# A graph network kernel: short VectorE operations through PSUM, two small steps on GpSimd, centred score weights, other orders

### What is the reference?

```python
e = leaky_relu(asrc[:, :, None, :] + adst[:, None, :, :], 0.2)
e = where(mask[..., None], e, NEG_INF)
out = einsum('bsdh,bshf->bdhf', softmax(e, axis=1), xl)
...
for l in range(3):
    si = x @ attn_w[l, :d]
    sj = x @ attn_w[l, d:]
    scores = si[:, :, None] + sj[:, None, :] + attn_b[l]
    attn = softmax(where(mask, leaky(scores), -inf), axis=-1)
    h = layernorm(x + einsum('bij,bjd->bid', attn, x), g1[l], beta1[l])
    x = layernorm(h + gelu(h @ W1[l] + b1[l]) @ W2[l] + b2[l], g2[l], beta2[l])
...
scores = einsum('bmj,bnj->bmn', h @ attn, h)          # the dot layer
x_out = einsum('bmn,bnd->bmd', softmax(where(adj == 0, -inf, scores)), h)
```

### Which lines change?

The shift of an attention was three operations of 128x4 from SBUF to SBUF; it becomes four of 128x1 that write the PSUM bank of `arow` and one that reads it. The dot layer's shift goes from three operations in SBUF to two, by way of PSUM. For these the score columns are scaled by 0.2 instead of 0.8, and the exponential gets a scale of 4, so the third score column falls away. The negated mean of a layer norm is made by GpSimd, ahead of its other operations. The score weights of the attention layers 1 and 2 have their mean taken off beforehand, so the correction by the mean falls away, and the remaining scaling and addition (`score`) are done by GpSimd. `ORDER` and `BEHIND` of all four engines are others. The diff, cut:

```diff
-STEEP = 1.0 - SLOPE
-FLAT = SLOPE / STEEP
+STEEP = (1.0 - SLOPE) / SLOPE
...
-BEHIND = {"PE": 2, "DVE": 1, "ACT": 1, "POOL": 24}
+BEHIND = {"PE": 7, "DVE": 5, "ACT": 2, "POOL": 5}
 ORDER = {
...
@@ gpsimd
                     if name == "moments":
                         c = norm_c[u]
                         pool.wait_ge(S["moments"][u], done(g, "moments", n))
-                        at = pool.tensor_tensor(c[:, 0, :], mv[u][:, :, 1], c_eps[:, :], ALU.add)
-                        link(at)
+                        pool.tensor_tensor(c[:, 2, :], mv[u][:, :, 0], c_neg1[:, :], ALU.mult)
+                        link(pool.tensor_tensor(c[:, 0, :], mv[u][:, :, 1], c_eps[:, :], ALU.add))
                         link(pool.tensor_tensor(c[:, 1, :], c[:, 0, :], c_half[:, :], ALU.pow))
                         pool.tensor_tensor(c[:, 3, :], c[:, 2, :], c[:, 1, :], ALU.mult).then_inc(S["rstd"][u], 1)
...
+                    elif name == "score" and 0 < n < LAYERS:
+                        both = [P, 2, T]
+                        pool.wait_ge(S["raw"][u], done(g, "raw", n))
+                        pool.wait_ge(S["rstd"][u], done(g, "rstd", ("a", 2 * n - 1)))
+                        link(pool.tensor_tensor(ab2[u][:, :, :], raw[u][:, :, :],
+                                                norm_c[u][:, 1, :].unsqueeze(1).broadcast_to(both), ALU.mult))
+                        pool.tensor_tensor(ab2[u][:, :, :], ab2[u][:, :, :], sc_b[:, n - 1, :, :],
+                                           ALU.add).then_inc(S["cols"][u], 1)
                     elif name == "scaled":
...
@@ scalar
-                            act.activation(z, z, ACT.Exp, bias=a_flat(u, n)[:, t:t + 1]).then_inc(S["exp"][u], 1)
+                            act.activation(z, z, ACT.Exp, bias=a_cols(u, n)[:, t:t + 1],
+                                           scale=STEEP).then_inc(S["exp"][u], 1)
...
@@ tensor
                     elif name == "weights":
-                        pe.wait_ge(S["shift"][u], done(g, "shift", n))
-                        spread(("mrow", n), cols[u][:, n % 2, 2, :])
+                        after(("arow", n))
+                        spread(("mrow", n), cols[u][:, n % 2, 1, :])
...
@@ vector
+                        fold(dve.tensor_scalar(w, w, mean, None, ALU.subtract))
...
                     elif name == "moments":
...
-                        link(ins)
-                        dve.tensor_scalar(norm_c[u][:, 2, :], mv[u][:, :, 0], -1.0, None,
-                                          ALU.mult).then_inc(S["moments"][u], 1)
+                        ins.then_inc(S["moments"][u], 1)
...
                     elif name == "score":
...
-                            dve.wait_ge(S["moments"][u], done(g, "moments", ("a", 2 * n - 1)))
-                            link(dve.tensor_tensor(r[:, 1, :, :], sc_g[:, n - 1, :, :],
-                                                   norm_c[u][:, 2, :].unsqueeze(1).broadcast_to(both), ALU.mult))
-                            link(dve.tensor_tensor(r[:, 0, :, :], r[:, 0, :, :], r[:, 1, :, :], ALU.add))
-                            dve.wait_ge(S["rstd"][u], done(g, "rstd", ("a", 2 * n - 1)))
-                            link(dve.tensor_tensor(r[:, 0, :, :], r[:, 0, :, :],
-                                                   norm_c[u][:, 1, :].unsqueeze(1).broadcast_to(both), ALU.mult))
-                            dve.tensor_tensor(ab2[u][:, 0:2, :], r[:, 0, :, :], sc_b[:, n - 1, :, :],
-                                              ALU.add).then_inc(S["cols"][u], 1)
+                            ins.then_inc(S["raw"][u], 1)
                     elif name == "max":
...
-                        ins.then_inc(freed(u, key), 1)
-                        dve.wait_ge(freed(u, key), readout(g, key))
-                        if ATT_L1 < n < ATT_L2:
-                            dve.tensor_scalar(ab2[u][:, 2, :], ab2[u][:, 0, :], FLAT, None, ALU.mult)
-                        dve.tensor_scalar(c[:, 1, :], c[:, 0, :], FLAT, None, ALU.mult)
-                        link(dve.tensor_tensor(c[:, 0, :], c[:, 0, :], b_cols(u, n), ALU.add))
-                        dve.scalar_tensor_tensor(out=c[:, 2, :], in0=c[:, 0, :], scalar=0.0, in1=c[:, 1, :],
-                                                 op0=ALU.max, op1=ALU.add).then_inc(S["shift"][u], 1)
+                        link(ins)
+                        w = bank(u, key)[:, 0:T]
+                        for t in range(T):
+                            ins = dve.tensor_scalar(w[:, t:t + 1], c[:, 0, t:t + 1], b_cols(u, n)[:, t:t + 1], 0.0,
+                                                    ALU.add, ALU.max)
+                        link(ins)
+                        dve.scalar_tensor_tensor(out=c[:, 1, :], in0=c[:, 0, :], scalar=1.0 / STEEP, in1=w,
+                                                 op0=ALU.mult, op1=ALU.add).then_inc(freed(u, key), 1)
...
                     elif name == "dotscore":
...
-                        link(dve.tensor_scalar(c[:, 1, :], c[:, 0, :], 1e9, 0.0, ALU.mult, ALU.min))
-                        link(dve.tensor_tensor(c[:, 2, :], c[:, 1, :], c[:, 1, :], ALU.subtract))
-                        dve.scalar_tensor_tensor(out=c[:, 3, :], in0=c[:, 0, :], scalar=-1.0, in1=c[:, 2, :],
-                                                 op0=ALU.mult, op1=ALU.add).then_inc(S["dotmax"][u], 1)
+                        w = bank(u, key)
+                        link(dve.tensor_scalar(w[:, 0:T], c[:, 0, :], 1e9, 0.0, ALU.mult, ALU.min))
+                        dve.scalar_tensor_tensor(out=c[:, 1, :], in0=w[:, 0:T], scalar=0.0, in1=c[:, 0, :],
+                                                 op0=ALU.mult, op1=ALU.subtract).then_inc(freed(u, key), 1)
```

More of the change, by code:

```diff
@@ L68 @@
 STEPS = steps_of()
-BEHIND = {"PE": 2, "DVE": 1, "ACT": 1, "POOL": 24}
+BEHIND = {"PE": 7, "DVE": 5, "ACT": 2, "POOL": 5}
 ORDER = {
[L72 to L79, removed]
+    "PE": ("11111001010001001011001010110001100100011011101110100110001010101000001101101010011101001110"
+           "01010110011001001010101101001100101010001101000111010101101011101001000101010111101001011010"),
+    "DVE": ("11000111011100010000101011010100010010110011110011101100001010011111010110001000001110000100"
+            "01110101001011011111100100000011000011111010011111010000011110001000101001111001110101111001"),
+    "ACT": ("10001000101001100011101100010001010011101110110101001100001110000100110100111100100111001100"
+            "01001110100100101111000011010110010101100110000110100001111010110110010110101001101110111011"),
+    "POOL": ("10010001101101000110001101101010001010110011100011101011000101101010110000101111001101100011"
+             "10100010001001000110110100101000001010111000011011101110110000010011111101101100100011101111"),
 }
@@ L135, in plan @@
             mark("cols", n)
+            if 0 < n < LAYERS:
+                mark("raw", n)
         elif name == "max":
             groups += [("arow", n), ("brow", n)]
-            mark("shift", n)
             mark("leaky", *[(n, t) for t in range(T - 1)])
@@ L162, in plan @@
             groups += [("dots", t) for t in range(T)]
-            mark("dotmax", 0)
             mark("dotexp", 0)
@@ L171, in plan @@
     return groups, marks
-POOL_LINKS = 10 * 2 + 5
-DVE_LINKS = 87
+POOL_LINKS = 27
+DVE_LINKS = 78
 def gnn_kernel(nc, x, adj, w1, as1, ad1, b1, w2, as2, ad2, b2, aw, ab, fw1, fb1, fw2, fb2, g1, be1, g2, be2,
@@ L204, in gnn_kernel @@
         W1 = sb("W1", [P, KC, D1])
-        W2 = sb("W2", [P, T, D + 3])
+        W2 = sb("W2", [P, T, D + 2])
         FW1 = sb("FW1", [P, LAYERS, KC, FF])
@@ L224, in gnn_kernel @@
         b3col = sb("b3col", [P, KC])
-        wa1 = sb("wa1", [P, KC, 3 * HEADS])
+        wa1 = sb("wa1", [P, KC, 2 * HEADS])
         sc_sum = sb("sc_sum", [P, 2, LAYERS - 1, 2])
-        sc_g = sb("sc_g", [P, LAYERS - 1, 2, T])
         sc_b = sb("sc_b", [P, LAYERS - 1, 2, T])
@@ L249, in gnn_kernel @@
         junk = per_unit("junk", [P, T, N], BF16)
[L250 to L253, removed]
+        ab1 = per_unit("ab1", [P, T, 2 * HEADS])
+        ab2 = per_unit("ab2", [P, 2, T])
+        raw = per_unit("raw", [P, 2, T])
+        cols = per_unit("cols", [P, 2, 2, T])
         stats = per_unit("stats", [P, T, 6])
@@ L257, in gnn_kernel @@
         rden = per_unit("rden", [P, T])
-        dmax = per_unit("dmax", [P, 4, T])
+        dmax = per_unit("dmax", [P, 2, T])
         dden = per_unit("dden", [P, T])
@@ L475, in run @@
                                                ALU.add).then_inc(s_late, 1)
-                            pool.wait_ge(s_late, 1)
+                            pool.wait_ge(s_late, 2)
                     if name == "moments":
@@ L588, in run @@
                             act.activation(HX[u][:, t, 0:D], bank(u, key)[:, 0:D], ACT.Copy)
-                            act.activation(ab2[u][:, :, t], bank(u, key)[:, D:D + 3],
+                            act.activation(ab2[u][:, :, t], bank(u, key)[:, D:D + 2],
```

(63 more changed lines are left out.)

8 lines of the change are left out of this document (1 added, 7 removed).

### What did one profiled run look like?

One profiled execution on the slowest core, in us unless ns is written; L12 is line 12 of the kernel. 1 busy time (PEld: TensorE's weight loads), 2 busy tenths in 40 slices (PEclk: granted clock), 3 DMA queues, 4 the chain that ended last, 5 costly groups with the idle time before them and its releaser, 6 DMA issues.

```text
span 3683.5 us, 50834 instructions
## 1 busy us (share of the span) xinstructions
PE 3227.3 (88%) x14552; PEld 2410.8 (65%) x14552; DVE 2240.7 (61%) x7509; ACT 1776.3 (48%) x3015; POOL 1333.8 (36%) x1280
## 2 busy tenths in 40 slices
PE   6899888998889987899888998889988899888997
PEld 4667666676666666666666666666666666666665
DVE  6754676546765467654676555855558555586555
ACT  4554455443554435544365443654436444364543
POOL 4343242442424424344243441424414244143431
PEclk8999989999899999999989999999999999999999
DMA  5000000001000010000100000000000000000000
GB/s 170 1 1 1 18 29 1 1 1 40 9 1 1 1 41 7 1 1 9 33 7 1 1 18 24 7 1 1 18 25 7 1 1 18 25 7 1 1 1 12
DMA packets 34967, 49.84 MB, mean 14 GB/s; under 512 B 2128, under 2 KB 24400, under 8 KB 34640
## 3 DMA queue, kind: packets, MB, share of 16 engines
q1 hardware_dynamic: 34640, 46.03, 3.9%
HBM read 37.64 MB, written 8.39 MB: 12 GB/s over the span
## 4 chain that ended last, share of the span: by engine, by line
issue 35%; PE 29%; DVE 16%; POOL 15%; ACT 3%; DVEq 1%; POOLq 0%; DMA 0%; SPq 0%; ACTq 0%
PE ring L707 19%; POOL Z L506 5%; PE ring L786 5%; DVE junk L1001 4%; POOL HX L513 3%; DVE Z L1017 2%; POOL norm_c L482 2%; DVE junk L968 2%; POOL HX L514 2%; PE ring L822 2%; PE ring L701 1%; PE ring L694 1%; ACT Z L611 1%; DVE cols L1009 1%; DVE G L1060 1%
## 5 line engine op out<-in xcount | busy, mean ns | idle before, releaser
L707 PE MATMUL ring<-HT,FW 128*128 128x512 f32 x1536 | 680.0, 594 | 20.3 <-ACT HT L546 18.8
L480 POOL TENSOR_TENSOR norm_c<-mv,c_eps 128x4 f32<-128x4 f32 x160 | 39.7, 248 | 1370.4 <-DVE norm_c L953 1368.9
L506 POOL TENSOR_TENSOR Z<-Z,MN 128x512 f32<-128x512 f32 x320 | 364.7, 1170 | 440.7 <-ACT Z L601 440.5
L707 PEld LDWEIGHTS ring<-HT,FW 128*128 128x128 f32 x1536 | 285.5, 190 | 341.4 <-issue 333.5
L611 ACT ACTIVATE Z<-Z,ab 128x512 f32<-128x512 f32 x576 | 370.6, 711 | 269.8 <-DVE Z L1017 269.7
L1017 DVE TENSOR_TENSOR Z<-Z,ring 128x512 f32<-128x512 f32 x576 | 358.1, 681 | 93.1 <-PE ring L694 80.4
L601 ACT ACTIVATE Z<-ring,ab 128x512 f32<-128x512 f32 x576 | 346.9, 689 | 104.6 <-PE ring L694 104.6
L506 POOL TENSOR_TENSOR Z<-Z,MT 128x512 f32<-128x512 f32 x256 | 287.6, 1155 | 289.2 <-ACT Z L601 289.2
L707 PE MATMUL ring<-FW,V 128*128 128x256 f32 x1536 | 370.0, 384 | 1.3 <-issue 1.3
L707 PE MATMUL ring<-FW,G 128*128 128x256 f32 x1536 | 363.0, 379 | 0.0
L1048 DVE RECIPROCAL rden<-ring 128x1 f32<-128x1 f32 x576 | 88.1, 162 | 408.8 <-PE ring L786 249.4
(11 more groups left out here) (144 smaller groups left out, 5665.9 us busy)
## 6 DMA issues: line engine op xcount, KB each, us to landing
Z<-in_adj SPq DMA_DIRECT2D x16, 1024.0 KB, 7.0
V<-in_x SPq DMA_DIRECT2D x16, 512.0 KB, 4.0
out<-Z SPq DMA_DIRECT2D x16, 512.0 KB, 3.1
FW<-in_L_gnn_W SPq DMA_DIRECT2D x6, 1024.0 KB, 10.8
W<-in_L_gnn_W SPq DMA_DIRECT2D x2, 512.0 KB, 8.3
s_row<-in_L_gnn_attn_w SPq DMA_DIRECT2D x6, 128.0 KB, 10.2
fb2row<-in_L_gnn_b SPq DMA_DIRECT2D x1, 384.0 KB, 5.5
g1row<-in_L_gnn_g SPq DMA_DIRECT2D x1, 384.0 KB, 6.0
```

What stands on the lines that cost most here:

```text
L506: pool.tensor_tensor(z[:, t, :], z[:, t, :], masks(u, n)[0][:, t, :], ALU.add).then_inc(S["masked"][u], 1)
L707: ins = pe.matmul(b[:, 0:width], lhs(k), rhs(k), start=(k == 0), stop=(k == chunks - 1))
```

### How long did it take before?

| | before |
|---|---|
| time, median of three | 3689.94 us |
| profiled execution, its own time | 3685.24 us |
| its span | 3683.5 us |
| PE busy | 3227.3 us (88%) |
| DVE busy | 2240.7 us (61%) |
| ACT busy | 1776.3 us (48%) |
| POOL busy | 1333.8 us (36%) |
| mean granted TensorE clock | 0.953 |
| chain that ended last | issue 35%, PE 29%, DVE 16%, POOL 15%, ACT 3% |

### What happened to the run time?

New time over old: 0.9586, so faster.

| | before | after |
|---|---|---|
| time, median of four runs | 3689.01 us | 3535.51 us |
| ratio | 1 | 0.9586, 95% interval 0.9569 to 0.9602 |
| span of the profiled execution | 3683.5 us | 3533.1 us |
| PE busy | 3227.3 us | 3183.4 us |
| PE not busy (span less busy) | 456.2 us | 349.7 us |

The kernel is 153.5 us faster, and the forecast of 3620 us was 84.5 us too high, more than half of that gain. Of the 150.4 us that the span lost, 106.5 us are time in which TensorE does not work, and 43.9 us are the same 14552 matmuls taking less time.

The account below looks back on a forecast made before the run. The prediction took TensorE to bound the kernel, busy for 3227.3 of 3683.5 us. Gains of 120 us less charges of 50 us made 70 us less: 3620 us, range 3560 to 3685 us.

Parts of the forecast that it names:

- 10 for the dot layer: Dot layer's shift: perhaps 10 us gained of the 35.6 us of TensorE waits behind its exponential.
- 10 for the negated mean: Negated mean of the layer norm: some 10 us gained.
- the 50 us taken off: Charges against the 120 us of gains: 20 us for GpSimd's score scaling, 30 us for handed-on gains and new orders.
- The wait that was to shrink: TensorE's spreads behind the attention shift: 92 of 144 waited, 203.3 us in all; 1.1 us less each, 100 us.
- VectorE held up in SBUF by GpSimd's mask additions, and freed by PSUM: Attention shift: three operations take 1.78 us, held up while GpSimd adds the mask; by way of PSUM 0.7 us.
- 20 us charged for the score scaling behind GpSimd's long operations: GpSimd's score scaling comes after two `scaled` operations of 2.38 and 2.17 us in 32 attentions: 20 us lost.
- one rival of the forecast: Scores 4.5 us late in 32 attentions (144 us), shift gives 60 us: about 3770 or 3720 us; slower: chance 0.13.
- 30 us charged for gains handed on to the next wait and for new orders: In-order engines hand part of any gain to the next wait, and the orders are new: 30 us lost.

### Why the gain was twice the forecast

The main cause of the 153.5 us is the new form of the shift. With the shift alone changed and all else as before, the kernel took 3585.8 us against about 3688 us: 102 us. With the shift alone put back into the changed kernel it took 3613.2 us: 78 us more. The other 50 us come from the new step orders and the small operations together. The forecast added up gains of 120 us (100 for the shift, 10 for the dot layer, 10 for the negated mean) and took off 50 us; what failed are the 50 us taken off, as the runs show about 102 us plus 50 us.

**The wait that was to shrink, 92 times 1.1 us, is 100 us.** This was right in size, but in part by luck. The stage got shorter by 1.25 us in the timelines and not by 1.1 us; the forecast had counted no hand-overs in the old one. But with the shift alone changed, TensorE's wait for it fell only from 203.3 to 143.8 us, by 59.5 us, 0.65 us for each of the 92 waits. Its whole idle time fell by 68.6 us, and another 27.2 us came because the same 14552 matmuls took less time. In the whole change it is 106.5 us of idle and 43.9 us of busy time, while the mean granted clock rose from 0.953 to 0.970. The forecast had no term for matmuls that get shorter when TensorE waits less. The clock is one cause of it: the granted clock changes between 1.2 and 2.4 GHz in every run, and the four kernels with TensorE idle for 487.9, 456.2, 387.6 and 349.7 us had a mean of 0.940, 0.953, 0.956 and 0.970. By the Trainium skill's page "TensorE: Matmul & The Clock Gate", Part 1, the clock of the array depends on how busy it has been; this case's runs agree in direction, from a clock of 0.940 with 3275.3 us of matmuls to 0.970 with 3183.4 us. In size the clock does not explain all. With the shift alone it rose from 0.953 to 0.956, which by proportion would make 3227.3 us of matmuls about 10 us shorter (an estimate), and 27.2 us were measured. What made the other 17 us stays open.

**VectorE held up in SBUF by GpSimd's mask additions, and freed by PSUM.** The cause was right, the cure only in part. The stage went from 2.03 us to 0.78 us in the timelines, near the 0.7 us forecast. But with the same five operations and their scratch column left in SBUF the kernel took 3543.8 us, 8 us more than through PSUM, while three operations of 128x4 in SBUF took 3613.2 us. The delay belongs to the form of an operation: `tensor_scalar` of 128x4 took up to 1143 ns, the last operation with two SBUF inputs 1007 ns in the median, and in the timelines each ended just behind one of GpSimd's additions. A `tensor_scalar` of 128x1 in SBUF stayed at 202 to 216 ns. The Trainium skill's page "SBUF — State Buffer", section "Who interferes with whom", states that a DVE instruction with two SBUF inputs contends with a GpSimd instruction that reads SBUF, that one in a 2-port mode, which `tensor_scalar` can enter, does too, and that one with at most one SBUF input outside these modes does not. By that rule the last operation is delayed in SBUF and free with an operand in PSUM; the traces agree (384 against 158 ns). In which mode the `tensor_scalar` of 128x4 ran, no run here shows.

**20 us charged for the score scaling behind GpSimd's long operations.** This failed: under the new orders it cost nothing. The scaling, moved to GpSimd, stands in its order behind two operations of over 2 us each, and one rival of the forecast had the scores 4.5 us late in each of 32 attentions with nothing to cover it. That was real at nearly full size under the old orders: with all new operations and the old orders TensorE waited 32 times 4.2 us, 133.1 us, and the kernel took 3760.9 us. Under the new orders this wait is 5.2 us, and putting the scaling back on VectorE leaves the time at 3535.5 us. The new orders are hardly a gain of their own (3683.2 us with the old operations, 4 to 9 us less); with them this move is free. Of the kernels measured, the one with the old orders paid nearly the whole wait and the one with the new orders nothing; a charge in between fits neither.

**30 us charged for gains handed on to the next wait and for new orders.** This failed, and by more. In sum nothing was lost to it: the new orders gave 22 us once the shift was short (3585.8 to 3563.4 us), and the rest of the change another 28 us (to 3535.5 us). Single waits did grow, those of matmuls behind ScalarE's `HT`, `V` and `G` from 46.6 to 79.1 us in all between the kernel before and the changed one, but TensorE's idle time as a whole fell by 106.5 us. The forecast gave the new orders no gain at all. They do not pay with the long shift, where another wait, that of the spreads behind VectorE's `G`, grew from 5.0 to 44.6 us; with the short shift under the same orders it is 15.5 us. The negated mean, put back alone, cost 5 us where 10 us were forecast, and runs of one kernel differ by as much. The dot layer's 10 us were not measured alone. With the old orders the operations of its shift went from 477, 615 and 618 ns to 166 and 162 ns, and the wait behind its exponential only from 35.6 to 34.5 us, so the runs give no support for them.

What stays open is the inside of the last 28 us. Three of its parts put back singly gave 0, 5 and 1 us. TensorE's wait behind the dot layer's exponential fell by 12 us between the kernel with only the shift and the orders changed (42.4 us) and the changed kernel (30.1 us), for a reason that no run shows.

### What carries over to other kernels?

Look in the lines view for short operations whose mean is several times their minimum, and in the timeline for what the other engine does meanwhile; then change the form (one SBUF input, one column at a time with per-partition scalars, an operand in PSUM) of those whose end TensorE waits for, and leave the others. The two operations of the score scaling were also delayed on VectorE under the new orders (608 and 649 ns in the mean, 166 ns at the least), and to move them away was worth nothing. A move of work to another in-order engine and the step orders have to be judged together: here the same operations gave 1.019 with the old orders and 0.959 with the new ones. When TensorE waits less, count that its matmuls may get shorter too, here by 27 us with 69 us of idle time and by 44 us with 107 us.

### What was not expected of the hardware?

Four 128x1 operations with a per-partition scalar, back to back on VectorE, took 0.58 us together in the timelines and were never delayed by GpSimd, in SBUF (202 to 216 ns) or in PSUM (209 to 224 ns). A 128x4 operation in SBUF that was delayed by GpSimd's additions ended just behind the end of one of them in the timelines, so a chain of such operations can wait for one addition (1.12 us) after the other: of the three in the shift, two waited. With one such operation in place of two, the mean delay of the last one was 0.22 us and not 0.75 us (384 and 913 ns against 161 ns undelayed). The timelines suggest why: behind a delayed operation the last one starts when an addition has just begun, and otherwise somewhere within one.
